# Longer loop bodies in a two-layer convolution and attention kernel, with attention's stores and rows of maxima issued by the sync engine

**Trace summary.** One profiled execution on the slowest core, in us unless ns is written; L12 is line 12 of the kernel. 1 busy time (PEld: TensorE's weight loads), 2 busy tenths in 40 slices (PEclk: granted clock), 3 DMA queues, 4 the chain that ended last, 5 costly groups with the idle time before them and its releaser, 6 DMA issues. The chain is left out here.

```text
span 6358.9 us, 101253 instructions
## 1 busy us (share of the span) xinstructions
PE 5634.9 (89%) x31248; PEld 5316.8 (84%) x31248; DVE 4063.4 (64%) x6118; ACT 3689.2 (58%) x5612; POOL 2452.6 (39%) x1215
## 2 busy tenths in 40 slices
PE   8868885999999999999999999999867876999999
PEld 7867873998889898989898998889867866898888
DVE  7755554777767676776677777777436765545445
ACT  3334441787778777877787887778712334343333
POOL 5522220555555555555555555555403530000000
PEclk9989996999999999999999999999989998999999
DMA  3356554112121212121211212121194355111111
GB/s 105 109 141 198 186 182 104 27 28 50 28 50 28 50 28 50 28 44 34 43 35 27 50 28 50 28 50 28 45 258 135 110 132 162 42 38 53 34 46 45
DMA packets 533855, 462.26 MB, mean 73 GB/s; under 512 B 326432, under 2 KB 514528, under 8 KB 524000
## 3 DMA queue, kind: packets, MB, share of 16 engines
q1 hardware_dynamic: 455392, 441.55, 27.3%
q10 hardware_dynamic: 77952, 14.47, 1.3%
HBM read 266.88 MB, written 188.74 MB: 72 GB/s over the span
## 5 line engine op out<-in xcount | busy, mean ns | idle before, releaser
L879 POOL TENSOR_TENSOR a_e_lo<-a_e_full,a_e_hi 128x768 fp32r<-128x768 f32 x864 | 1910.3, 2211 | 1661.4 <-ACT a_e_hi L889 1596.5
L960 DVE TENSOR_REDUCE a_mx_part<-a_ps_m 128x2 f32<-128x768 f32 x1728 | 1655.0, 958 | 1006.0 <-PE a_ps_m L1019 915.8
L924 ACT ACTIVATE a_e_full<-a_ps_s 128x768 f32<-128x768 f32 x1728 | 1406.1, 814 | 661.2 <-PE a_ps_s L1034 588.1
L889 ACT ACTIVATE a_e_hi<-a_e_full 128x768 fp32r<-128x768 f32 x1728 | 1448.8, 839 | 0.0
L1034 PE MATMUL a_ps_s<-a_q,a_k_hi 113*128 113x384 f32 x3456 | 1187.6, 344 | 45.9 <-issue 44.8
L1034 PE MATMUL a_ps_s<-a_q,a_k_lo 113*128 113x384 f32 x3456 | 1182.8, 342 | 0.0
L1019 PE MATMUL a_ps_m<-a_k_hi,a_q 112*128 112x384 f32 x3456 | 926.1, 350 | 113.8 <-DVE a_mx_part L960 77.5
L1048 PE MATMUL a_ps_o<-a_e_hi,a_v 128*97 128x384 f32 x3456 | 924.9, 349 | 8.8 <-ACT a_o_t L895 7.3
L1048 PE MATMUL a_ps_o<-a_e_lo,a_v 128*97 128x384 f32 x3456 | 895.6, 341 | 0.0
L953 DVE TENSOR_TENSOR a_e_lo<-a_e_full,a_e_hi 128x768 fp32r<-128x768 f32 x864 | 860.7, 996 | 39.6 <-ACT a_e_hi L889 39.6
L1019 PEld LDWEIGHTS a_ps_m<-a_k_hi,a_q 112*128 112x128 f32 x3456 | 648.8, 195 | 151.7 <-DVE a_mx_part L960 115.3
(11 more groups left out here) (148 smaller groups left out, 7687.6 us busy)
## 6 DMA issues: line engine op xcount, KB each, us to landing
local<-c_res SPq DMA_DIRECT2D x192, 168.0 KB, 2.1
v<-n_v SPq DMA_DIRECT2D x24, 1152.0 KB, 4.4
a_k_hi<-k_hi SPq DMA_DIRECT2D x64, 432.0 KB, 9.7
a_k_lo<-k_lo SPq DMA_DIRECT2D x64, 432.0 KB, 15.4
a_v<-v SPq DMA_DIRECT2D x32, 864.0 KB, 14.1
c_tap_raw<-in_taps SPq DMA_DIRECT2D x192, 96.0 KB, 2.1
c_x_raw<-in_x_conv SPq DMA_DIRECT2D x96, 144.0 KB, 2.2
n_xc<-in_x SPq DMA_DIRECT2D x24, 576.0 KB, 5.9
```

The source lines that it names most:

```text
L879: pool.tensor_tensor(e_lo[:, e], e_full[:, e], f32(e_hi[:, e]), ALU.subtract).then_inc(lo_pool, 1)
L889: act.activation(e_hi[:, slot(par, n)], e_full[:, slot(par, n)], ACT.Copy).then_inc(e_hi_made, 1)
L924: act.activation(e_full[:, slot(par, n)], ps_s[:, n % 2, :, 0:CHUNK], ACT.Exp, scale=float(HD) ** -0.5).then_inc(e_made, 1)
L960: dve.tensor_reduce(mx_part[:, par, t, 2 * pair:2 * pair + 2], ps_m[:, :, 0:CHUNK], AX.X, ALU.max).then_inc(mx_red[u % 2], 1)
```

**Old kernel.**

| | us |
|---|---|
| median of 3 runs | 6369.9 (6360.73 to 6371.66) |
| the profiled execution | 6360.69 |
| its span | 6358.9 |
| PE busy, share of the span | 5634.9 (89%) |
| DVE busy | 4063.4 (64%) |
| ACT busy | 3689.2 (58%) |
| POOL busy | 2452.6 (39%) |

**Reference program.**

```
local = depthwise_conv7x7(x) * bn_scale + bn_shift            # layer 0
q, k, v = layernorm(x tokens) @ qkv_w.T + qkv_b               # 8 heads of 48
q = q + layernorm(local tokens)
out = softmax(q k^T / sqrt(48)) v
y = x + out @ proj_w.T + proj_b
h = layernorm(depthwise_conv7x7(y) + dw_b) @ w1 + b1          # layer 1
h = gelu(h); h = grn_g * h * nx + grn_b + h
result = y + h @ w2 + b2
```

**Change tried.**

**Loops.** In `conv_stage` the body of the loop holds 18 groups in place of 3 (5 turns). `qkv_stage`, `norm_stage` and `project_stage` are written out without a loop. In `attend_stage` the body holds 10 heads in place of 2 (3 turns in place of 15).

**qkv.** The order on the engines inside a chunk changes: the steps of the layer norms and the low parts of V and K are interleaved on DVE, ACT's follow them, and PE turns chunk `it-1` of x to channels before it turns chunk `it` of the local convolution to tokens. The first input and the first half of the local convolution are loaded ahead of the parameters, and the split of the weights moves into the first body.

**Attention.** The turn of the maxima and ACT's copy of the row stand `TURN_LAG` = 4 steps behind the fold (steps 17 and 44) in place of one. Head 0's 42 units of maxima use three banks in turn, `ps_m` and the two halves of `ps_s`. SP issues the six stores of `o_tok` and the two rows of maxima of each head, in place of ACT. The start values are written by six smaller memsets on DVE and four on POOL.

**Projection and layer 1's convolution.** `y_conv` and its stores are gone; the convolution loads its input from `y`, in four pieces of 288 bytes for each partition in place of one of 1152.

```diff
 def conv_stage(...):
-    LAST = PG // 3 - 1
+    TURN = 18
+    FULL_TURNS = (PG - 3) // TURN
...
-            with eng.Fori(1, LAST) as i:
-                for k in range(3):
-                    body(i * 3 + k, k)
+            with eng.Fori(0, FULL_TURNS) as i:
+                for k in range(TURN):
+                    body(i * TURN + 3 + k, k % 3)
 def qkv_stage(...):
-                with eng.Fori(1, nb) as i:
-                    for j in range(NCH):
-                        body(i * NCH + j, j)
+            for it in range(NCH, S):
+                body(it, it % NCH)
...
+                if earlier(it, 1):
+                    at_least(pe, l_full_made, n * CT)
+                    channels(n * 2, 0, (j + 1) % 2)
                 if now(it):
                     half = j // 3
                     tokens(it * 2 + 1, lc[:, half], j % 3 * CHUNK)
-                if earlier(it, 1):
-                    at_least(pe, l_full_made, n * CT)
-                    channels(n * 2, 0, (j + 1) % 2)
 def attend_stage(...):
+    TURN_LAG = 4
+    TURN = 10
+    AHEAD = STEPS - MAX_FROM
...
-                with eng.Fori(0, (NHEAD - 2) // 2) as i:
-                    body(i * 2 + 1, 1, main=True, prev=True, nxt=True)
-                    body(i * 2 + 2, 0, main=True, prev=True, nxt=True)
+            with eng.Fori(0, (NHEAD - 2) // TURN) as i:
+                for j in range(1, TURN + 1):
+                    body(i * TURN + j, j % 2, main=True, prev=True, nxt=True)
+        def max_bank(h, u):
+            if isinstance(h, int) and h == 0 and u < AHEAD and u % 3:
+                return ps_s[:, u % 3 - 1, :, 0:CHUNK]
+            return ps_m[:, :, 0:CHUNK]
...
             load(0, first=True)
-            for g in range(1, NHEAD):
-                load(g)
+            row(0, 0)
+            for h in range(NHEAD):
+                if h + 1 < NHEAD:
+                    load(h + 1)
+                if h:
+                    store(h - 1, NCH - 1)
+                row(h, 1)
+                for c in range(NCH - 1):
+                    if c == 3 and h + 1 < NHEAD:
+                        row(h + 1, 0)
+                    store(h, c)
...
-                    if nxt and n == FOLD_0_AT + 1:
+                    if nxt and n == FOLD_0_AT + TURN_LAG:
                         row_of_maxima(h + 1, 1 - par, 0)
-                    if main and n == FOLD_1_AT + 1:
+                    if main and n == FOLD_1_AT + TURN_LAG:
                         row_of_maxima(h, par, 1)
-                    if main and n - 4 in COMB_AT:
-                        store(h, COMB_AT[n - 4])
 def project_stage(...):
-                    if s % 3 == 2:
-                        at_least(sp, conv_stored, n * CT * 16)
-                        for t in range(CT):
-                            sp.dma_start(y_conv[t * P:(t + 1) * P, n % 2 * HALF_S:(n % 2 + 1) * HALF_S, n // 2],
-                                         yt[:, n % 2, t].rearrange("p (s n) -> p s n", n=RUN)).then_inc(conv_stored, 16)
```

More of the change, by code:

```diff
@@ L352, in _ @@
         def _(sp):
[L353 to L358, removed]
             def cols(t, s):
@@ L470, in body @@
                 k, m = j % 2, (j + 1) % 2
-                if now(it):
+                begins, turns, ends = now(it), earlier(it, 1), earlier(it, 2)
+                if ends:
+                    v_high(s, j, 0)
+                if begins:
                     deviation(it * 2)
[L473 to L480, removed]
-                if earlier(it, 1):
+                if ends:
+                    v_high(s, j, 1)
+                    v_high(s, j, 2)
+                if turns:
                     at_least(act, lo_made, (n - 1) * CT)
@@ L485, in body @@
                         affine(full[:, m, t], n * 2, t).then_inc(full_made, 1)
[L486 to L493, removed]
+                        if t < CT - 1:
+                            high(n, m, t)
+                if ends:
+                    k_high(s, j, 0)
+                if turns:
+                    high(n, m, CT - 1)
+                if begins:
+                    deviation(it * 2 + 1)
+                if it == 0:
+                    act.wait_ge(par_in, 96)
+                    act.activation(flat(wv_hi), wv_raw[:], ACT.Copy).then_inc(w_split, 1)
+                    act.activation(flat(wqk_hi), wqk_raw[:], ACT.Copy).then_inc(w_split, 1)
+                if ends:
+                    k_high(s, j, 1)
+                    k_high(s, j, 2)
+                if turns:
                     at_least(act, out_taken, (n - 1) * OUTS)
@@ L624, in chunks @@
                 body(it, it)
-            if nb > 1:
-                with eng.Fori(1, nb) as i:
-                    for j in range(NCH):
-                        body(i * NCH + j, j)
+            for it in range(NCH, S):
+                body(it, it % NCH)
             body(S, 0)
@@ L841, in load @@
                 b, h = g // HEADS, g % HEADS
-                if not first:
+                if first:
+                    sp.wait_ge(made_dve, MADE)
+                else:
                     sp.wait_ge(q_k_hi_in, g * 64)
@@ L1030, in scores @@
                 at_least(pe, e_made, h * STEPS + n - 1)
+                if isinstance(h, int) and h == 0 and n < 2:
+                    for odd in range(2):
+                        pe.wait_ge(mx_red[odd], AHEAD // 2)
                 for t in range(2):
@@ L1227, in _ @@
             turn(0, 0)
[L1228 to L1235 removed]
+            for it in range(1, S):
+                turn(it, it % 2)
+                mul(it - 1, (it - 1) % 2)
+            mul(S - 1, (S - 1) % 2)
 def mlp_stage(nc, ident, ones, n1, w1_src, w2_src, b1, grn_g, grn_b, b2, y, out, nb=B):
```

269 lines of the change are left out of this document (148 added, 121 removed).

**Estimate beforehand.** PE and its waits were taken to bound attention and qkv, and transfers also the projection. Terms of -96, -103, -43, -106, -56, -6 and -3 sum to -413 from 6360.7; forecast 5951 us, 8 in 10 for 5895 to 6025.

**Outcome.** Faster: a run takes 8.2% less time than it did.

The changed kernel takes 5842.7 us (median of 3 runs, 5841.7 to 5846.0), against 6369.9 before: a ratio of 0.918, with a 95% interval of 0.916 to 0.920. The profiled execution took 5842.67, with a span of 5840.9. It is 518 us shorter than the one that the prediction summed against, where the sum was 413 and the low end of the range 5895. The gain was there and on the side that was forecast, but a quarter more than the sum and outside the range.

What follows compares the result with a forecast made beforehand.

Steps and rivals of the forecast that it cites:

- The turn: Attention: PE's wait for `o_tok` at the turn of the maxima goes, -96 us (bounds -80 and -100).
- The loop ends: Attention: 14 loop ends become 2, twelve at 8.6 us each, -103 us (bounds -84 and -113).
- qkv: Chunks fall from 24.37 to 19.3 us without stalls on V's and K's low parts, -106 us (bounds -81 and -119).
- The 0.6 us for margins: In qkv, a chunk estimated at 18.7 us was taken as 19.3, since margins were a few tenths only.
- Head 0: Attention's start: three banks bring the 42 units of maxima from 85.2 to 43 us, -43 (bounds -38 and -45).
- the projection: Without the second copy, chunks of 6.66 us in place of 9.15; together -56 us (bounds -35 and -65).
- Convolutions, norm, sync issue: Fewer loop ends: -6 us for both convolutions, -3 for norm; SP issuing in place of ACT in attention: 0.
- The first three: Transfers take over in qkv, 5997 (0.10); convolutions' long bodies pause, 6026 (0.06); rows of maxima late in SP's queue, slower (0.025).
- The second rival: The convolutions' long bodies pause at their loop ends, four in each of two stages at 8.6 us: 6026 us, chance 0.06.
- the fifth: All margins hold: qkv chunks of 18.7 us and the projection at its bound, 5910 us or somewhat under, chance 0.10.
- five signs of being right: No `o_tok` turn wait; two PE issue waits; head 0 units 1.0; qkv chunks 18.7 to 20; projection turns 6.5 to 7.

Runs made afterwards that it cites:

- the short low part on GpSimd: Changed kernel with two heads in attention's loop body, late turn, and GpSimd's low part of a score cut from 768 columns to 8: 5927.7 us.
- both edits undone: Changed kernel with two heads in attention's loop body again and the turn of the maxima one step behind the fold again: 6103.7 us.

**Why the prediction was wrong.**

Of the 105 us by which the sum fell short, 48 are in attention's heads, 34 in qkv, 14 in the projection and the rest in smaller terms. Two steps failed in the heads: the turn was priced by its idle row alone, and the turn and the loop ends were priced apart.

**The turn.** The prediction priced it at the 96 us of its row in the list of waits, with -100 as the bound. With ten heads in the body it is worth 126.6 us (shown). A wait's row holds PE's idle time, and what the idle time does to the products behind it is in no such row. It can be read in the trace of before, at the turn of 1407.21 in the earlier trace rows: PE was idle for 1.92 us of the 3 ahead of it, and the three behind it have PE busy throughout at half the clock.

```profile
1404.20:1407.20 3.00, 1.09 (x9) 0.96 (x7) 2.22 (x4) 1.54 (x2) 1.62 (x2) 0.99 0.00 0
1407.40:1410.40 3.00, 3.00 (x11) 2.88 (x11) 0.00 (x0) 0.36 (x2) 0.82 (x1) 0.50 0.01 2
```

The prediction subtracted this kind of loss at one place, qkv's nine transposes, and nowhere else. By the time between scores in the trace of before, the two steps with a turn and a combine were 1.34 and 2.22 us longer than a step with a combine alone, 3.56 a head, 114 in 32 heads, which already is more than 96.

**The loop ends.** The mean of 8.6 us was taken over ends of the kernel before, where the turn's stall at step 14 cut short what an end left behind (four of the 14 ends begin the state, and all four are over there). An end without collisions came to 6.7 (the short low part on GpSimd). Of the heads' 247.4 us the turn explains 126.6, which leaves 121 for the twelve ends, 10 each, above the bound of 9.4. But the two terms can't be added or split: taken alone, ten heads are worth 258.6 us with the late turn (shown), and 134.4 with the early one (6103.7 - 5969.3). The step that failed is that each edit has a price of its own. What was missed is that DVE and GpSimd hinder each other; the sum treated a duration as fixed. That GpSimd's long low part is needed for the long heads is shown by the run with the short one; that a turn's stall ends them is borne out by all twelve stretches with the early turn. There is luck in the 247 too: in the profiled execution neither of the changed kernel's two ends fell into the state, while four of its variants with ten heads had one or two that did, at up to 20 us each. The Trainium skill, "SBUF — State Buffer", section "SBUF: two separate sides", has the rule: a GpSimd instruction that reads SBUF and a DVE instruction with two inputs in SBUF take one pair of ports as an exclusive lock, the first holds it for its whole instruction, and the other stands still. The trace agrees, with DVE's end 0.81 to 0.92 us after GpSimd's in all 205 cases where GpSimd began first. No row says what makes a loop end fall into this state or not: with two heads four of 14 did (three of them for long), with both edits undone seven of 14.

**qkv.** The mechanism was right, the low parts of V and K and the slow transposes, and the chunk was mis-sized: 18.3 against 19.3, and against a bound of 18.7. The 0.6 us for margins was unneeded. The windows from the third chunk's start to the last one's, before and after, say where the rest is:

```profile
426.75:938.44 511.69, 422.27 (x2459) 405.54 (x2458) 263.69 (x650) 212.02 (x421) 125.12 (x125) 0.93 0.58 187
413.50:799.29 385.79, 385.68 (x2458) 376.70 (x2458) 263.41 (x650) 210.10 (x419) 125.81 (x125) 1.00 0.76 249
```

PE's busy time fell by 1.74 us a chunk, as was estimated (1.0 and 0.7). Its idle time fell by 4.25, where the one chunk that was read had 1.32 + 2.66 = 3.98: one chunk stood for the mean. The new order holds by PE's swap: without it the chunk is 19.83; DVE's interleaving was not run by itself. The 21 chunks make 126 of the 139.6; the rest is the stage's start and end, which the prediction left at 0.

**Head 0 and the projection.** Both mechanisms were right. Head 0's units came to 0.86 us, under the 0.96 that one reduction lasts, as DVE starts a reduction of another bank before the last has ended; the price was 43 and it measured 47. In the projection the prediction took 6.66 us a chunk from a row that still held a wait for `o`; without the copy's traffic it is (4291.80 - 4161.36) / 21 = 6.2, 62 us in place of 52, and the rest is the copy at its end.

**Convolutions, norm, sync issue.** The convolutions gave 5.6 and 5.9 (forecast 6 in both, less 2), norm nothing. The move to SP, priced at 0, gave what can't be told from 0 in time and 0.2 to 0.4 us a head in the traces (6.5 and 11.8 in 32 heads).

**The rivals.** The first three did not come: behind the first loads PE waits for no transfer in qkv at a DMA share of 0.75, no idle time with "issue" in the convolutions is over 1.0 us, and PE waits for no row. The second rival came from the Trainium skill's rule on code fetch ("Runtime: NRT & Kernel Launch", "Instruction fetch mechanics"). The trace does not speak against it: at attention's two ends PE is idle for 6.2 us in all with no semaphore as the cause, and 18 groups brought no such pause; that code fetch is the cause no run shows. The range failed on the side where a rival was least developed: the fifth, "all margins hold", was right in kind, but it stopped at 5910, since its bounds came from the same idle rows as the terms (and the last 9 of its sum stands for no term that it names). Of the prediction's five signs of being right, the turn's row and PE's two waits for issue came as said, and the head 0 units, qkv's chunks and the projection's turns all went past their bounds.

**What to carry to other kernels.**

A row of waits is not the price of a stall, and bounds it on neither side: a row of 93 us cost 126.6, and one of 102 cost nothing where the stall ended something dearer. Look at the granted clock of the microseconds behind it and at the distance between equal steps as well. Compare PE's busy time with that of the same products at full clock; the difference is to be had as well. Take the mean of a stall over all its places, not one place. Where two engines slow each other, a stall can be what puts them back in step, so test edits together, and look for single long heads before a difference of 20 us is put down to an edit.

**What the hardware showed unexpectedly.**

One subtraction of 128x768 on DVE took 0.95 us or up to 2.63, by whether GpSimd's subtraction had begun first, and once begun behind a loop end this went on for as long as 273 us. A stall of 1.92 us on PE was followed by 3 us at half clock in one place and at full clock in another (the turns at 1407.21 and 1302.70 in the earlier trace rows); what decides it no run here shows.
